# Fine-row tiles laid over the stored inputs' tiles, and small loads asked for behind the second weights

## The chip, the cores and the metric

The kernel runs on one core of one Trainium2 chip. The metric is the device time of one execution, in microseconds (us). The engines named below are TensorE (PE in the views; PEld is its weight load), VectorE (DVE), ScalarE (ACT), GpSimd (POOL) and SyncE (SP). SP, ACT and POOL also issue the DMAs.

## The reference

```python
def reference(x, coarse, attend_w, select_w, offset_w, om_w, om_b, dcn_w, dcn_b):
    # x [4, 64, 64, 256], coarse [4, 32, 32, 256], float32
    fine = group_norm(x)                                    # 32 groups of 8 channels
    coarse_up = resize(coarse, (4, 64, 64, 256), 'bilinear')
    attn = sigmoid(conv1x1(mean(fine, (1, 2)), attend_w))
    fine_cal = conv1x1(fine * (attn + 1.0), select_w)
    align = conv1x1(concat([fine_cal, coarse_up * 2.0]), offset_w)
    om = conv3x3_same(align, om_w, om_b)                    # 216 channels
    off, mask = om[..., :144], sigmoid(om[..., 144:])       # 8 groups x 9 taps
    aligned = dcn_v2(coarse_up, off, mask, dcn_w, dcn_b)    # deformable 3x3 convolution
    return x + relu(aligned) + fine_cal
```

## The kernel before

The kernel is three programs in a row, each with a list of instructions per engine written out by hand. An engine goes from one program to the next by itself; at the start of a program it waits (`entered`) only on the semaphores that the program before hands over.

**First program** (`statistics_and_weights`, lines 166 to 544). It reads x in 32 blocks of 512 pixels (512 KB each), turns each block by TensorE so that channels lie on partitions, keeps the turned block in one of three tiles `xt0` to `xt2`, counts its statistics on VectorE and stores it to `xt_d` in memory. Between blocks it multiplies the two weights `offset_w` (tile `ow`) and `om_w` (tile `omw`, nine loads, one for each tap) into 42 merged products, 6 for every 4 blocks.

- SP's queue, in order: `ident`, `ow`, the nine taps of `omw` (the second weights), four blocks of x (`chunk`), two small constants, then the other 28 blocks, each as soon as its buffer is free (lines 234 to 248).
- POOL's queue, in order: two rims of `coarse`, its first row, 256 pixels of it (`cs`), `select_w` (`sel`), 28 loads for the 216 bias values (`omb`), four loads of coordinates (lines 384 to 400); then four small clears, a wait on the nine taps, and three additions over rows of `omw` that make `mid` (lines 401 to 410). `mid` is read from the 31st product on.
- TensorE turns the first weights (`turn_weights`), and then, block by block, makes one or two products (line 273) and turns the block (line 333). After blocks 8, 12 and 16 it turns the rims, 256 pixels of `coarse` and its first row (`turn_rims`, `turn_rows`, `turn_first_row`); `turn_rows` waits until every small load but the rims and the coordinates has landed (`early.loaded`).
- ACT copies each turned block to `xt` and issues its store (lines 364 and 366).

**Second program** (`offsets_and_calibration`, lines 547 to 1167). It starts with twelve products of the coarse edges (`rim_products`, line 756), which alternate between two PSUM banks: TensorE writes one, ACT copies it to the tile `rim` (`keep_rims`, line 867). Then come the group statistics (`gate`), the first coarse products (`zb`, line 772, kept in `z`), the calibrated fine rows (`normalise`, `calibrate`) and the convolution over `fine` (line 798), 32 times. The helper `inputs_stored` waits until every block is counted and every store to `xt_d` has landed. SP calls it before it loads `xs` back from `xt_d`, and ACT, POOL and DVE call it as well, since tiles of the second program take the place in SBUF of tiles of the first. Tiles lie in the order in which they are allocated: with the order before (`fine`, `z`, `rim`, `part`), `z` and `rim` fall on `chunk` and `xt`.

**Third program** (`sample_and_project`, from line 1170). It samples and projects 64 strips; the change does not touch it.

Of the kernel before, what the change touches and what calls it, by code (L numbers as in the profile page):

```python
# [15 lines left out]
NG, NK = 8, 9  # L16
# [3 lines left out]
CH = C // 128  # L20
HP = H + 2
# [18 lines left out]
f32r = mybir.dt.float32r  # L40
# [125 lines left out]
def statistics_and_weights(nc, block, sem, lasting, x, coarse, attend_w, select_w, om_w, om_b, offset_w, ident_d, gmean_d, coords_d, ident, tables, held, xt_d,  # L166
# [9 lines left out]
    with ExitStack() as ctx:  # L176
# [35 lines left out]
        tap_loaded = [sem(f"tap_loaded{k}") for k in range(NK)]  # L212
# [19 lines left out]
        @block.sync  # L232
        def _(sp):
            sp.dma_start(ident[:], ident_d).then_inc(w_loaded, 16)
            sp.dma_start(ow[:], offset_w.rearrange("(i p) m -> p i m", p=128)).then_inc(w_loaded, 16)
            by_tap = om_w.rearrange("u v (m p) o -> (u v) p m o", p=128)
            for k in range(NK):
                sp.dma_start(omw[:, k], by_tap[k]).then_inc(tap_loaded[k], 16)
            for n in range(NBUF):
                sp.dma_start(chunk[n][:], x_v[n]).then_inc(x_loaded[n], 16)  # L240
            sp.dma_start(gmean, gmean_d).then_inc(consts, 16)
            sp.dma_start(att, attend_w.rearrange("(h p) f -> p h f", p=128)).then_inc(consts, 16)
            with sp.Fori(1, NS // NBUF) as m:
                for i in range(NBUF):

                    sp.wait_ge(x_turned, 2 * (NBUF * m + i - NBUF + 1))
                    sp.dma_start(chunk[i][:], x_v[bass.ds(NBUF * m + i, 1)].rearrange("o p t c -> (o p) t c")
                                 ).then_inc(x_loaded[i], 16)
# [132 lines left out]

        @block.gpsimd
        def _(pool):
            columns = coarse.rearrange("b h w c -> (b h) w c")
            for e in range(2):
                pool.dma_start(early.rim_raw[:, e], columns[:, (HC - 1) * e]).then_inc(early.rims_loaded, 16)
            pixels = coarse.rearrange("b h w c -> (b h w) c")
            pool.dma_start(early.first_row, pixels[0:HC]).then_inc(early.loaded, 16)
            for t in range(2):
                pool.dma_start(early.cs[:, t], pixels[HC + 128 * t:HC + 128 * t + 128]).then_inc(early.loaded, 16)  # L390
            pool.dma_start(early.sel[:], select_w.rearrange("(h p) f -> p h f", p=128)).then_inc(early.loaded, 16)
            with nc.allow_non_contiguous_dma(reason="216 bias values, once"):
                for k, t in ((k, t) for k in range(NK) for t in range(3)):
                    at, step = (2 * k + t, 2 * NK) if t < 2 else (2 * GK + k, NK)
                    for c, first, m in bias_pieces(TAPC * k + NG * t):
                        src = bass.AP(tensor=om_b.tensor, offset=at + step * first, ap=[[step, m], [1, 1]])
                        pool.dma_start(early.omb[c % OMC:c % OMC + m, c // OMC:c // OMC + 1], src).then_inc(early.loaded, 16)
            by_row = coords_d.rearrange("(j r c) n -> r j c n", j=BLK, r=4)
            for r in range(4):
                pool.dma_start(coords[32 * r:32 * r + 32], by_row[r]).then_inc(coords_loaded, 16)  # L400
            for t in cT[0] + cT[1]:
                nc.gpsimd.memset(t[:, :, :, CP:CP + 2].bitcast(f32), 0.0).then_inc(early.padded, 1)
            row = lambda dy: omw[:, 3 * dy:3 * dy + 3]
            for k in range(NK):
                pool.wait_ge(tap_loaded[k], 16)
            nc.gpsimd.tensor_tensor(mid[:, 1], row(0), row(2), ALU.add).then_inc(row_sums, 1)
            pool.wait_ge(row_sums, 1)
            nc.gpsimd.tensor_tensor(mid[:, 0], mid[:, 1], row(1), ALU.add).then_inc(row_sums, 1)
            pool.wait_ge(row_sums, 2)
            nc.gpsimd.tensor_tensor(mid[:, 1], mid[:, 1], row(1), ALU.subtract).then_inc(row_sums, 1)  # L410
# [136 lines left out]
def offsets_and_calibration(nc, block, sem, ended, counted, turned_stored, early, gate, xt_d, coarse, cpad, wf, wc, scale, shift, om_d, r_d, flag, shared, strip, tables):  # L547
# [12 lines left out]
    with ExitStack() as ctx:  # L560
# [4 lines left out]
        r = sb("r", [128, CH, 512])  # L565
        slab = [sb(f"slab{i}", [128, CH, 10, HP]) for i in range(2)]
        mix = [sb(f"mix{i}", [128, CH, 4, HP]) for i in range(2)]
        fine = [[sb(f"fine{i}_{q}", [128, 4, CH, 4, HP], f32r) for q in range(2)] for i in range(2)]
        z = sb("z", [OMC, 3, 2, NRING, VW])
        rim = sb("rim", [OMC, 6, 2, B * HC + 1])  # L570
        part = sb("part", [OMC, 2, 2, 4, VW])
        omT = [shared[0:OMC, 1024 * i:1024 * (i + 1)].rearrange("p (o y x) -> p o y x", o=2, y=8) for i in range(2)]
        ext = sb("ext", [OMC, 2, NS])
# [73 lines left out]
        def inputs_stored(e):  # L647
            e.wait_ge(*counted)
            for stored, value in turned_stored:
                e.wait_ge(stored, value)  # L650
# [193 lines left out]
        @block.scalar  # L844
        def _(act):
            entered(act)
            inputs_stored(act)
            def keep_slab(g, i):
                if known(g):
                    w(act, "mixed", 4 * (g - 1))  # L850
# [5 lines left out]
            def keep_fine(g, i):  # L856

                if known(g):
                    w(act, "conv_done", 2 * (g - 1))
                    for j in range(4):  # L860
                        w(act, "mixed", 4 * g + j + 1)
                        nc.scalar.copy(fine[i % 2][0][:, j], mix[j % 2][:]).then_inc(s["fine_hi"], 1)
# [33 lines left out]
            def keep_groups(u, i, o, dys, read=0, edged=0):  # L896
                if unit_known(u):
                    w(act, "part_term", TERMS * read)
                    w(act, "edged", edged)
                    for dy in dys:  # L900
                        keep_group(u, i, o, dy)
# [10 lines left out]
            keep_groups(0, 0, 1, range(0, 1))  # L912
            keep_slab(1, 1)
            keep_groups(0, 0, 1, range(1, 2))
            keep_fine(0, 0)
            keep_groups(0, 0, 1, range(2, 3))
            split_coarse(1, 1)
# [19 lines left out]
        @block.gpsimd  # L937
        def _(pool):
            entered(pool)
            inputs_stored(pool)  # L940

            for t in slab:
                nc.gpsimd.memset(t[:], 0.0).then_inc(s["cleared"], 1)
            nc.gpsimd.memset(rim[:, :, :, B * HC], 0.0).then_inc(s["cleared"], 1)

            def store_r(g, i):
                if known(g):
                    w(pool, "r_done", 2 * (g + 1))
                    pool.dma_start(r_d.rearrange("(h p) x -> p h x", p=128)[:, :, bass.ds(RPAD + 512 * g, 512)], r[:]
                                   ).then_inc(r_stored, 16)  # L950

            store_r(0, 0)
            store_r(1, 1)

            def batch(b):
                for n in range(SB):
                    g = b * SB + n
                    store_r(g + 2, n + 2)
            loop(pool, batch)
            pool.wait_ge(r_stored, 16 * NS)  # L960

        @block.vector
        def _(dve):
# [152 lines left out]

            gate.variances(dve)
            gate.scales(dve)
            inputs_stored(dve)
            normalise(0, 0, 0)  # L1120
            dve.wait_ge(s["cleared"], CLEARED)
            add_x(0, 0)
# [870 lines left out]
```

## Time and profile before

| | |
|---|---|
| median of three runs | 3037.21 us (3033.69 to 3037.76) |
| the profiled execution's own time | 3035.96 us |
| its span, first to last instruction | 3034.3 us |
| granted TensorE clock, mean over the span | 0.987 |

In the views of the profile, times are us from the start of the span. A row of a timeline merges instructions of one line that follow each other; in brackets stands how long the engine was idle before it and what ended that. The clock is the granted share of full speed: 1.00 is 2.4 GHz and 0.50 is 1.2 GHz.

### The profile page before, as it was taken

Reading aid. Unit: us, or ns where it says so; the run is one execution under the profiler, and the core shown is the slowest. Engines: PE = TensorE matmul, PEld = TensorE weight load, DVE = VectorE, ACT = ScalarE, POOL = GpSimd, SP = SyncE. Lnnn points to the kernel's source line nnn. Section 1 sums busy time; section 2 is a strip of 40 time slices with the busy share of each in tenths; the row PEclk is TensorE's granted clock in tenths of the full one; section 3 lists DMA queues with packets and bytes.
Section 4 is the critical chain, followed back from the end, with each engine's and each line's share of the span. In section 5 each row is a group of like instructions: output and inputs, shape, how many; then the busy total and the mean of one; then the engine's idle time right before and its main releaser. Section 6 shows DMA issues by size and latency. Waiting matters only on the chain.

```text
span 3034.3 us, 84622 instructions
## 1 busy us (share of the span) xinstructions
PE 2950.8 (97%) x33542; PEld 2592.9 (85%) x33542; DVE 2495.8 (82%) x4298; ACT 1490.5 (49%) x2776; POOL 268.7 (9%) x491
## 2 busy tenths in 40 slices
PE   7899999999999959999999999999999999999998
PEld 7889999999999948888888888888888888888887
DVE  5578888888888898888888888888888888888881
ACT  2331221221222146666666666666666666666662
POOL 4000000000000010101011010101010111101010
PEclk9899999999999979999999999999999999999999
DMA  9642442332433242223323333332222322333332
GB/s 315 233 142 44 67 87 44 67 64 44 67 64 53 33 70 56 60 67 66 77 64 58 67 58 66 74 68 58 66 66 58 81 58 63 59 65 60 66 63 53
DMA packets 452505, 226.89 MB, mean 75 GB/s; under 512 B 232244, under 2 KB 430500, under 8 KB 451956
## 3 DMA queue, kind: packets, MB, share of 16 engines
q1 hardware_dynamic: 414912, 159.66, 27.6%
q10 hardware_dynamic: 30700, 43.15, 4.2%
q0 software_dynamic: 6512, 18.73, 2.1%
q8 instruction: 273, 4.47, 0.6%
q14 instruction: 108, 0.88, 0.1%
HBM read 104.73 MB, written 72.01 MB: 58 GB/s over the span
## 4 chain that ended last, share of the span: by engine, by line
PE 62%; DVE 2%; issue 1%; POOL 0%; DMA 0%; ACT 0%; SPq 0%; POOLq 0%; DVEq 0%
PE eb L1685 34%; PE tb L1268 16%; PE vb L1290 10%; PE eb L1303 1%; PE tb L124 1%; DVE wt L1262 1%; DVE part L1067 0%; DMA rt<-r_d 0%; DVE taps_all L1248 0%; DVE taps_all L1245 0%; DVE part L1088 0%; DVE taps_all L1231 0%; DVE val L1643 0%; POOL val L1459 0%; POOL res L1488 0%
## 5 line engine op out<-in xcount | busy, mean ns | idle before, releaser
L1685 PE MATMUL eb<-val,wd 128*128 128x256 f32 (+1 forms) x4680 | 1216.7, 383 | 2.9 <-POOL gate L1481 2.9
L1273 ACT COPY wtT<-tb 128x512 f32<-128x512 f32 x1152 | 666.4, 585 | 623.2 <-PE tb L1268 621.7
L1685 PEld LDWEIGHTS eb<-val,wd 128*128 128x128 f32 x4680 | 792.6, 190 | 124.0 <-issue 60.8
L1268 PE MATMUL tb<-ident,wt 128*128 128x128 f32 x4608 | 696.0, 274 | 23.4 <-DVE wt L1262 20.4
L1262 DVE TENSOR_TENSOR wt<-taps_all 128x768 f32<-128x768 f32 x768 | 698.8, 952 | 24.3 <-PE tb L1268 21.9
L1268 PEld LDWEIGHTS tb<-ident,wt 128*128 128x128 f32 x4608 | 571.3, 141 | 132.7 <-DVE wt L1262 24.1
L798 PE MATMUL conv<-fine,wf 128*108 128x256 f32 x4464 | 565.7, 287 | 4.0 <-DVE shared L1113 4.0
L798 PEld LDWEIGHTS conv<-fine,wf 128*108 128x108 f32 x4464 | 548.3, 172 | 19.1 <-issue 14.4
L1643 DVE COPY val<-vb 128x432 f32<-128x432 f32 (+1 forms) x384 | 212.9, 554 | 256.7 <-PE vb L1290 256.4
L772 PE MATMUL zb<-cT,wc 128*108 128x272 f32 (+1 forms) x1728 | 236.3, 296 | 0.0
L772 PEld LDWEIGHTS zb<-cT,wc 128*108 128x108 f32 x1728 | 231.0, 175 | 1.0 <-issue 1.0
L893 ACT COPY z<-zb 108x238 f32<-108x238 f32 (+2 forms) x192 | 54.9, 324 | 341.5 <-PE zb L772 341.5
L1459 POOL COPY val<-val 128x12 f32<-128x12 f32 x256 | 100.6, 425 | 1322.3 <-ACT val L1545 889.4
L1545 ACT COPY val<-vb 128x432 f32<-128x432 f32 (+1 forms) x384 | 201.0, 523 | 19.7 <-PE vb L1290 8.2
L1067 DVE SCALAR_TENSOR_TENSOR part<-z,part 108x544 f32<-108x544 f32 (+2 forms) x304 | 177.6, 632 | 4.4
L1245 DVE SCALAR_TENSOR_TENSOR taps_all<-taps_all 128x1152 f32<-128x1152 f32 x128 | 173.0, 1351 | 3.9 <-ACT taps_all L1241 3.9
L1236 ACT ACTIVATE taps_all<-taps_all 128x1152 f32<-128x1152 f32 x128 | 150.4, 1175 | 36.3 <-DVE taps_all L1231 36.3
L1241 ACT ACTIVATE taps_all<-taps_all,k 128x1152 f32<-128x1152 f32 x128 | 161.7, 1263 | 0.1
L1290 PE MATMUL vb<-wtT,win 64*32 64x144 f32 x8192 | 158.2, 286 | 2.7 <-DVE val L1643 2.3
L1290 PE MATMUL vb<-wtT,shared 64*32 64x144 f32 x8192 | 157.8, 286 | 2.2 <-issue 2.2
L1290 PEld LDWEIGHTS vb<-wtT,win 64*32 64x32 f32 x8192 | 119.6, 105 | 25.3 <-issue 24.6
L1290 PEld LDWEIGHTS vb<-wtT,shared 64*32 64x32 f32 x8192 | 119.3, 105 | 23.6 <-issue 23.5
(165 smaller groups left out, 2513.7 us busy)
## 6 DMA issues: line engine op xcount, KB each, us to landing
val<-val SPq DMA_DIRECT2D x128, 396.0 KB, 3.8
held<-om_d SPq DMA_DIRECT2D x1152, 12.0 KB
chunk<-in_x SPq DMA_DIRECT2D x32, 512.0 KB, 6.1
xt_d<-xt ACTq DMA_DIRECT2D x32, 512.0 KB, 5.6
xs<-xt_d SPq DMA_DIRECT2D x32, 512.0 KB, 4.3
r_d<-r POOLq DMA_DIRECT2D x32, 512.0 KB, 6.1
rt<-r_d SPq DMA_DIRECT2D x63, 256.0 KB, 4.5
out<-ot ACTq DMA_DIRECT2D x63, 256.0 KB, 2.1
```

The lines of the kernel that those rows point to most:

```text
L772: last = nc.tensor.matmul(bank[0:OMC, 0:m * cols].rearrange("p (y x) -> p y x", y=m), wc[wp][:, h, dy, dx, OMC * o:OMC * (o + 1)], cT[i % ...
L798: last = nc.tensor.matmul(product(g, o, j), wf[wp][:, h, j, dx, OMC * o:OMC * (o + 1)], fine[i % 2][ip][:, j, h, :, dx:dx + W], start=(k = ...
L1067: last = nc.vector.scalar_tensor_tensor(out=pr(t, at, m), in0=zr(dy, place, m), scalar=factor, in1=add_to, op0=ALU.mult, op1=ALU.add)
L1241: nc.scalar.activation(tap[q], tap[q], ACT.Identity, bias=k34[:], scale=-0.5).then_inc(chain, 1)
L1245: nc.vector.scalar_tensor_tensor(out=tap[q], in0=tap[q], scalar=0.5, in1=tap[q], op0=ALU.mult, op1=ALU.max).then_inc(chain, 1)
L1262: return nc.vector.tensor_tensor(wt[b][:, PER * d:PER * (d + 1), WQ * u:WQ * (u + 1)].rearrange("p k (a b) -> p k a b", a=WIN), of_rows(0) ...
L1268: last = nc.tensor.transpose(tb[b][:, 128 * j:128 * j + 128], wt[half][:, 4 * i + j, :], ident[:])
L1273: return nc.scalar.copy(dst, src) if e == "act" else nc.vector.tensor_copy(dst, src)
L1290: last = nc.tensor.matmul(bank_of(u, v)[32 * c:32 * c + 32, :, :, at:at + 4], win[part, window(j), 32 * c:32 * c + 32], weights[:, c, :, : ...
L1545: nc.scalar.copy(val[:, 0, :, 6 * p + 2:6 * p + 6, x:x + values.shape[3]], values).then_inc(sems["kept_near"], 1)
L1643: nc.vector.tensor_copy(val[:, 1, :, 6 * p + 2:6 * p + 6, x:x + values.shape[3]], values).then_inc(sems["kept_far"], 1)
L1685: done = nc.tensor.matmul(eb[q][:, 256 * fo:256 * fo + rows], wd[:, half, k, 128 * fo:128 * fo + 128], val[:, half, k, at:at + rows // W, ...
```

## The change

Three things change.

1. In the first program, POOL's nine waits on the taps of `omw` stand ahead of its small loads, no longer behind them.
2. In the second program, the four tiles `fine` are allocated behind `z` and `rim`, so that `fine` and a part of `part` lie over `chunk` and `xt`, and `z` and `rim` over weights of the first program.
3. ACT calls `inputs_stored` ahead of its first write to `fine`, no longer at its start; POOL and DVE no longer call it. SP's call stays.

```diff
@@ -381,6 +381,8 @@
         @block.gpsimd
         def _(pool):
+            for k in range(NK):
+                pool.wait_ge(tap_loaded[k], 16)
             columns = coarse.rearrange("b h w c -> (b h) w c")
             for e in range(2):
                 pool.dma_start(early.rim_raw[:, e], columns[:, (HC - 1) * e]).then_inc(early.rims_loaded, 16)
@@ -401,8 +403,6 @@
             for t in cT[0] + cT[1]:
                 nc.gpsimd.memset(t[:, :, :, CP:CP + 2].bitcast(f32), 0.0).then_inc(early.padded, 1)
             row = lambda dy: omw[:, 3 * dy:3 * dy + 3]
-            for k in range(NK):
-                pool.wait_ge(tap_loaded[k], 16)
             nc.gpsimd.tensor_tensor(mid[:, 1], row(0), row(2), ALU.add).then_inc(row_sums, 1)
@@ -565,9 +565,9 @@
-        fine = [[sb(f"fine{i}_{q}", [128, 4, CH, 4, HP], f32r) for q in range(2)] for i in range(2)]
         z = sb("z", [OMC, 3, 2, NRING, VW])
         rim = sb("rim", [OMC, 6, 2, B * HC + 1])
+        fine = [[sb(f"fine{i}_{q}", [128, 4, CH, 4, HP], f32r) for q in range(2)] for i in range(2)]
         part = sb("part", [OMC, 2, 2, 4, VW])
@@ -844,7 +844,6 @@
         @block.scalar
         def _(act):
             entered(act)
-            inputs_stored(act)
@@ -912,6 +911,7 @@
             keep_slab(1, 1)
             keep_groups(0, 0, 1, range(1, 2))
+            inputs_stored(act)
             keep_fine(0, 0)
@@ -937,7 +937,6 @@
         @block.gpsimd
         def _(pool):
             entered(pool)
-            inputs_stored(pool)
@@ -1116,7 +1115,6 @@
             gate.scales(dve)
-            inputs_stored(dve)
             normalise(0, 0, 0)
```

The first place is the start of POOL's queue. Before, these rows stand from the loads of 256 coarse pixels to the first addition (`held` is the tile that the rims lie in):

```order
L390 DMA cs<-in_L_conv_coarse 128x256 x2
L391 DMA sel<-in_L_conv_select_w 128x2x256
L397 DMA omb<-in_L_conv_om_b 8x1 x13
L397 DMA omb<-in_L_conv_om_b 4x1 x2
L397 DMA omb<-in_L_conv_om_b 8x1 x13
L400 DMA coords<-in_coords 32x1x1162 x4
L402 MEMSET cT_0 128x18x2
L402 MEMSET cT_1 128x18x2
L402 MEMSET cT_0 128x16x2
L402 MEMSET cT_1 128x16x2
L406 ISA
L406 TENSOR_TENSOR mid<-omw 128x2592 [waits a_tap_loaded5,a_tap_loaded4,a_tap_loaded6,a_tap_loaded3,a_tap_loaded7,a_tap_loaded2,a_tap_loaded8,a_tap_loaded1,a_tap_loaded0]
```

Now the same queue starts like this:

```order
L382 UNCONDITIONAL_BRANCH [waits barrier_Pool_Activation_PE_DVE_SP_gather]
L388 DMA held<-in_L_conv_coarse 128x256 [waits a_tap_loaded5,a_tap_loaded4,a_tap_loaded6,a_tap_loaded3,a_tap_loaded7,a_tap_loaded2,a_tap_loaded8,a_tap_loaded1,a_tap_loaded0]
L388 DMA held<-in_L_conv_coarse 128x256
L390 DMA held<-in_L_conv_coarse 32x256
L392 DMA cs<-in_L_conv_coarse 128x256 x2
L393 DMA sel<-in_L_conv_select_w 128x2x256
L399 DMA omb<-in_L_conv_om_b 8x1 x13
L399 DMA omb<-in_L_conv_om_b 4x1 x2
L399 DMA omb<-in_L_conv_om_b 8x1 x13
```

The wait on the taps moved from the first addition to the first load, and everything behind it on POOL keeps its order.

The second place is ACT's passage from the first program to the second: the copies and the store of the last block, and the first copies of the edge products. Before:

```order
L364 COPY xt1<-xps2 128x512 [waits a_xt_stored1,a_counted,a_x_turned]
L364 COPY xt1<-xps3 128x512 [waits a_xt_stored1,a_counted,a_x_turned]
L366 DMA xt_d<-xt1 128x2x512 [waits a_x_kept]
L844 UNCONDITIONAL_BRANCH
L867 COPY rim<-conv1 108x128 [waits a_xt_stored1,a_xt_stored0,a_xt_stored2,a_counted,b_z_done,a_x_turned,a_merged_out]
L867 COPY rim<-cal0 108x128 [waits b_z_done]
L867 COPY rim<-conv1 108x128 [waits b_z_done]
```

Now:

```order
L366 DMA xt_d<-xt1 128x2x512 [waits a_x_kept]
L844 UNCONDITIONAL_BRANCH
L866 COPY rim<-conv1 108x128 [waits b_z_done,a_x_turned,a_merged_out]
L866 COPY rim<-cal0 108x128 [waits b_z_done]
L866 COPY rim<-conv1 108x128 [waits b_z_done]
```

The first copy of an edge product no longer waits for the stores. Further down on ACT stand the rows that took the wait over, the first casts into `fine` (`slab1` is the calibrated block, `mix` its mixed rows):

```order
L852 COPY slab1<-cal1 128x8x64 [waits b_cal_done]
L890 ACTIVATE z<-zb2,omb32 108x306 [waits b_z_done]
L890 ACTIVATE z<-zb0,omb32 108x306 [waits b_z_done]
L861 CAST fine0_0<-mix0 128x528 [waits a_xt_stored2,a_xt_stored1,b_mixed,a_xt_stored0,a_counted]
L861 CAST fine0_0<-mix1 128x528 [waits b_mixed]
L861 CAST fine0_0<-mix0 128x528 [waits b_mixed]
```

The wait moved 30 instructions down, behind the edge products, the gate and the first coarse groups.

## Rows read from the trace of the kernel before

**Rows 1.** The page's line on busy time: us, share, instructions.

```profile
PE 2950.8 (97%) x33542; PEld 2592.9 (85%) x33542; DVE 2495.8 (82%) x4298; ACT 1490.5 (49%) x2776; POOL 268.7 (9%) x491
```

**Rows 2.** Stretches: busy us by engine, granted clock, DMA share, GB/s.

```profile
500.00:1000.00 500.00, 497.79 (x3662) 463.67 (x3661) 428.90 (x768) 120.07 (x288) 13.06 (x18) 1.00 0.35 59
```

**Rows 3.** Timeline of TensorE from 0 to 62: start, us, work.

```profile
22.51 1.97 PE L333 MATMUL xps<-ident,chunk 128*128 128x128 f32 x8 [6.92 <-DMA chunk<-in_x]
...
28.75 1.04 PE L333 MATMUL xps<-ident,chunk 128*128 128x128 f32 x8
...
34.89 1.04 PE L333 MATMUL xps<-ident,chunk 128*128 128x128 f32 x8
```

**Rows 4.** Timeline from 120 to 131.5, all engines.

```profile
127.50 0.38 ACTq L366 DMA_DIRECT2D xt_d<-xt  x1
...
130.37 0.89 SPq L656 DMA_DIRECT2D xs<-xt_d  x2
...
130.47 0.27 ACT L867 COPY rim<-conv 108x128 f32<-108x128 f32 x1 [3.00 <-DMA xt_d<-xt]
...
130.79 0.98 PE L756 MATMUL conv<-cT,wc 128*108 128x128 f32 x4 [3.00 <-ACT rim L867]
```

**Rows 5.** The DMA queues from 3.4 to 22.5: q1 is SP's, q0 POOL's.

```profile
DMA packets 7245, 6.60 MB, mean 345 GB/s; under 512 B 1136, under 2 KB 6579, under 8 KB 7245
...
q1 hardware_dynamic: 6077, 5.78, 92.9%
q0 software_dynamic: 1168, 0.82, 14.9%
```

**Rows 6.** The same queues from 14.8 to 15.9.

```profile
DMA packets 518, 0.37 MB, mean 340 GB/s; under 512 B 86, under 2 KB 518, under 8 KB 518
...
q1 hardware_dynamic: 444, 0.37, 107.6%
```

**Rows 7.** DMA issues from 20 to 62 and 0 to 62: times, KB, median us to landing.

```profile
chunk<-in_x SPq DMA_DIRECT2D x12, 512.0 KB, 6.4
...
omb<-in_L_conv_om_b POOLq DMA_DIRECT2D x26, 0.0 KB, 4.7
```

**Rows 8.** Timeline of POOL from 0 to 62.

```profile
1.44 1.31 POOL L386 DMA_DIRECT2D held<-in_L_conv_coarse  x2 [0.84 <-POOLq L1983]
...
5.05 13.93 POOL L397 DMA_DIRECT2D omb<-in_L_conv_om_b  x28
...
21.48 5.73 POOL L406 TENSOR_TENSOR mid<-omw 128x2592 f32<-128x2592 f32 x1
...
33.08 5.71 POOL L410 TENSOR_TENSOR mid<-mid,omw 128x2592 f32<-128x2592 f32 x1
```

**Rows 9.** Timeline of TensorE from 58 to 100.

```profile
63.13 0.63 PE L289 MATMUL turned<-ident,cs 128*128 128x128 f32 x4 [2.24 <-DVE cT L306]
...
78.53 3.18 PE L273 MATMUL wps<-omw,owT 128*128 128x216 f32 x8
...
92.57 1.63 PE L273 MATMUL wps<-mid,owT 128*128 128x216 f32 x8
```

**Rows 10.** Timeline from 100 to 160, all engines.

```profile
141.65 0.54 PE L490 MATMUL small<-mv,held 128*128 128x8 f32 x2
...
149.95 0.17 DVE L538 SCALAR_TENSOR_TENSOR scale<-gate,rstd 128x8 f32<-128x8 f32 x1 [5.16 <-ACT gate L511]
```

**Rows 11.** DMA issues from 128 to 132.

```profile
xs<-xt_d SPq DMA_DIRECT2D x2, 512.0 KB, 4.4
```

**Rows 12.** Stretches, columns as in the second group: the clock around the programs' border.

```profile
123.00:124.00 1.00, 0.68 (x3) 0.68 (x4) 0.07 (x1) 0.00 (x0) 0.00 (x0) 0.50 1.08 414
...
138.00:140.00 2.00, 2.00 (x13) 2.00 (x13) 0.00 (x0) 0.53 (x2) 0.00 (x0) 0.50 0.00 0
...
147.00:148.00 1.00, 1.00 (x10) 1.00 (x9) 0.00 (x0) 0.49 (x2) 0.00 (x0) 1.00 0.00 0
```

**Rows 13.** A stretch in which POOL and VectorE both work.

```profile
30.00:40.00 10.00, 10.00 (x66) 9.88 (x66) 8.95 (x26) 3.69 (x7) 8.70 (x2) 1.00 0.98 318
```

## The prediction

> **What bounds the kernel now.** I read the page's busy line first: TensorE is busy 97% of the span [rows 1]. Then the stretches: from 500 to 1000 it works 497.79 us of 500 [rows 2], so in the long loops nothing that the change touches can shorten the end; only a pause of TensorE at the start can. The timeline of that start shows two pauses that belong to the edited lines.
>
> The first ends at 22.51. TensorE has made one product and waits 6.92 us for the first block of x [rows 3]. Behind it TensorE sets its own pace: the block turned at 28.75 and the one two later at 34.89 are 6.14 us apart and no row between them is preceded by a pause, so two blocks and three products take 6.14 us of TensorE's own work [rows 3]. An earlier first block moves that whole chain.
>
> The second pause lies between the programs. ACT issues the last store of `xt` at 127.50, done at 127.88, and then stands still until 130.47, released by the landing of `xt_d`. TensorE, which needs the first edge product copied out of its bank before it may write the third, pauses 3.00 us until 130.79 [rows 4].
>
> **The small loads behind the second weights.** The first block lies on SP's queue behind `ident`, `ow` and nine taps, and the queues move without a hole: 6.60 MB from 3.4 to 22.5, 345 GB/s. 0.82 MB of these are POOL's small loads [rows 5]. With the wait moved ahead they leave this stretch: 0.82 MB at 345 GB/s is **2.4 us**. Two other countings bound it. SP's 5.78 MB at the 340 GB/s of a stretch in which its queue carries practically all bytes [rows 5, 6] take 17.0 of the 19.1 us: 2.1 us saved. By packet time, POOL's 14.9 of 107.8 hundredths of 19.1 us are 2.6 us. I take the middle one. That SP's queue runs as fast alone as beside POOL's is what [rows 6] is for; if it did not, the saving would be 0.
>
> Where do these loads go? The last tap has landed by 21.48, when POOL's first addition starts [rows 8], so by 19.1 afterwards. The first block's 512 KB follow the last tap at once and take 1.5 us at 345 GB/s; POOL's first issue alone takes half of 1.31 us [rows 8], so the two overlap by 0.9 us at most, which at half the engines each would cost the block 0.4 us. From then on the small loads share the engines with the later blocks. Each of these is asked for when its buffer is free, four blocks ahead, which is 2 times 6.14, or 12.3 us; it lands after 6.4 us [rows 3, 7]. The 5.9 us of cover hold the 2.4 us that the 0.82 MB take. Without that cover TensorE would wait up to 2.4 us at one of the next blocks and the gain would be gone.
>
> POOL's queue as a whole moves from 1.44 to about 19.1, by 17.7 us. What waits for it: the last bias load was issued by 18.98 and lands 4.7 us later [rows 7, 8], so now at 41.4. `turn_rows` on TensorE waits for it, with all later products and blocks queued behind, and ACT's scaling of the bias as well. TensorE was ready for it at 63.13 less 2.24, that is 60.89 [rows 9], and 2.4 earlier now, 58.5: 17.1 us of cover. The rims are first in POOL's queue and needed after block 8. The additions end at 33.08 + 5.71 = 38.79 before [rows 8] and at 56.5 now; the first product that reads `mid` stood at 92.57 [rows 9] and comes at 90.2. All of this costs nothing as long as POOL issues at its present pace.
>
> One rule of the skill speaks against that pace. The Trainium skill (SBUF — State Buffer, Who interferes with whom) says that some VectorE instructions lock GpSimd out of a shared port for their whole length, and that GpSimd, which writes the descriptors of its own DMAs through it, then issues late. The issues do move from a stretch with an idle VectorE into one with a busy one. The trace has no issue of POOL's small loads there, but it has POOL's additions: the third takes 5.71 us, most of it in a stretch where VectorE works 8.95 of 10 us, and the first 5.73 us, ahead of it [rows 8, 13]. A busy VectorE does not stretch them. By the rows the sum stays; what the rule would make of it is the slower rival below.
>
> **The overlay and the moved wait.** `z` and `rim` no longer lie on tiles that the stores still read, so ACT's first edge copy may start when ACT is free, at 127.88. With about 0.1 us for the step it starts at 128.0 instead of 130.47: **2.5 us**. TensorE keeps about 0.5 of its 3.00 us. The bounds are 3.00, the whole pause, and 0, if another wait ended equally late; the products that ACT waits for are done by 127.8 at the latest, since TensorE then pauses for 3.00 us until 130.79 [rows 4], so I see none.
>
> Does the rest follow? From the edges on it is one chain: twelve edge products alternating with ACT's copies, the group means on TensorE at 141.65, the gate, and the scales on VectorE at 149.95, released by ACT's gate [rows 10], which the first normalisation of `xs` follows. The only thing beside it is `xs`: SP still waits for the stores, issues its load at 130.37 [rows 4], and it lands 4.4 us later [rows 11], 13 us ahead of the scales, which come at 147.5 in that count. POOL's clears of `slab` merely start earlier. The wait that ACT now has ahead of `fine` is for stores that landed by 130.37, long before the first calibrated block; it costs nothing.
>
> **The sum.** 2.4 + 2.5 = 4.9 us, both early in one chain that TensorE bounds to the end. The profiled execution took 3035.96 us: 3031.1. The median of the three runs lies 1.25 us above it: 3032.3. I forecast **3032 us**.
>
> What blurs it is TensorE's clock. At 123, among the last blocks, it stands at 1.2 GHz and at 147 at 2.4 GHz again [rows 12]. Earlier, one product at 78.53 took 3.18 us where another takes 1.63 [rows 9], about the ratio of the two levels, so a short dip that comes or goes is worth 1.6 us either way. The forecast's own range is 3029 to 3035, which also takes in the bounds of the two terms.
>
> **The rivals.**
>
> *The first gain is used up by collisions* (13%). POOL's loads slow the second to fourth block enough that TensorE waits there. For it: the DMA engines are at 0.98 of their time between 30 and 40 already [rows 13]. Against it: the 5.9 us of cover. It leaves 2.5 us: 3034.7.
>
> *The second gain is not there* (6%): the change does not do what it says because ACT finds another wait, or the gate's chain takes it back. Only 2.4 us remain: 3034.8. The row on TensorE's pause, released by ACT alone, speaks against it.
>
> *The clock rises earlier* (12%). With the pause of 3.00 us gone, the edge products from 130.79 to 141.65 [rows 4, 10] might run at 2.4 GHz. At double speed they would save 5.4 us: 3027. Against it: the clock fell at 123, ahead of the pause, and from 138 to 140 it was still at 1.2 GHz although TensorE had worked without a break since 130.79 [rows 12].
>
> *Slower: POOL issues too slowly beside VectorE* (5%). The place is `turn_rows`. POOL's 34 issues from the rims to the last bias take 17.54 us, 0.52 each [rows 8]. At an extra 0.50 each, the 17.1 us of cover are used up; from 0.65 extra the 4.9 us are lost, too, and the kernel is slower. If each waited for 1.3 us in all beyond its own time, the last would land 34 times 1.3 = 44.2 us later, 27.1 past the cover: 3032.3 + 27.1 = 3059.
>
> That leaves 64% for the forecast. A measurement of this kernel tells about 0.2%, 6 us, from no change; the forecast lies at 4.9, inside it, with about a fifth of its range beyond 6. Faster by over 0.2% (below 3031.1): 0.14 from there and 0.12 from the clock, 0.26. Slower: 0.06. The rest, 0.68, is the same. The range from 3027 to 3036 takes in the clock rival and both lost gains, and leaves out the slower one and the tails.
>
> **What would show it.** Right: TensorE's first block turned near 20.1; POOL's rims issued at about 19, its additions ending near 56.5 at 5.7 us each; no pause at `turn_rows` beyond the 2.24 us that VectorE causes; ACT's first edge copy 0.5 us after its last store is issued, and no longer released by `xt_d`; the scales near 145. Wrong: a first block still near 22.5; a new wait for `chunk` between 22 and 45; a pause at `turn_rows` released by POOL's loads; a clock of 1.00 during the edge products; or a stall behind the scales that swallows the 4.9 us before 500.

## The result, and the profile after

The changed kernel takes 3031.25 us in the median of 11 runs (3029.43 to 3033.34). The kernel before took 3037.92 us in the 11 runs beside it (3033.69 to 3039.91). The ratio is 0.9981, with an interval from 0.9972 to 0.9989: 5.8 us less, with an interval from 3.3 to 8.5 us. The forecast was 3032 us and 4.9 us less. The profiled execution took 3032.4 us (span 3030.7, clock 0.985), only 3.6 us less than that of before, and much of this section is about that difference.

The page's line on busy time, and the stretch that answers to [rows 2]:

```profile
PE 2952.9 (97%) x33542; PEld 2595.6 (86%) x33542; DVE 2494.8 (82%) x4298; ACT 1491.5 (49%) x2776; POOL 269.7 (9%) x491
```

```profile
500.00:1000.00 500.00, 497.86 (x3656) 462.88 (x3655) 428.78 (x772) 120.50 (x287) 13.09 (x18) 1.00 0.35 59
```

The loops are as they were; the difference lies ahead of them. First the DMA queues from 3.4 us to the first block, now at 19.7 (packets, MB, share of 16 engines):

```profile
DMA packets 6070, 5.80 MB, mean 356 GB/s; under 512 B 176, under 2 KB 5585, under 8 KB 6070
...
q1 hardware_dynamic: 6070, 5.80, 107.4%
```

SP's queue is alone in this stretch. It carries the same bytes as in [rows 5], in 16.3 us instead of 19.1. TensorE's timeline from 0 to 62 answers to [rows 3] and to the row of `turn_rows` in [rows 9]:

```profile
19.72 1.97 PE L333 MATMUL xps<-ident,chunk 128*128 128x128 f32 x8 [4.85 <-DMA chunk<-in_x]
...
26.21 1.04 PE L333 MATMUL xps<-ident,chunk 128*128 128x128 f32 x8
...
32.34 1.04 PE L333 MATMUL xps<-ident,chunk 128*128 128x128 f32 x8
...
60.58 0.63 PE L289 MATMUL turned<-ident,cs 128*128 128x128 f32 x4 [2.24 <-DVE cT L306]
```

The first block is turned 2.79 us earlier, the second 2.54 us earlier (the two products between them took 4.89 us, and 4.65 before) and `turn_rows` comes 2.55 us earlier. No row between has a bracket that names `chunk`, although a block now takes 7.6 us to land in the median of 12 instead of 6.4 [rows 7]. POOL's timeline shows what moved in exchange (compare [rows 8]):

```profile
19.09 1.32 POOL L388 DMA_DIRECT2D held<-in_L_conv_coarse  x2 [18.49 <-DMA omw<-in_L_conv_om_w]
...
22.71 14.00 POOL L399 DMA_DIRECT2D omb<-in_L_conv_om_b  x28
36.70 2.23 POOL L402 DMA_DIRECT2D coords<-in_coords  x4
...
39.22 5.77 POOL L406 TENSOR_TENSOR mid<-omw 128x2592 f32<-128x2592 f32 x1
...
50.86 5.71 POOL L410 TENSOR_TENSOR mid<-mid,omw 128x2592 f32<-128x2592 f32 x1
```

Now the border of the two programs, all engines from 108 to 156 (compare [rows 4] and [rows 10]):

```profile
122.87 1.31 PE L756 MATMUL conv<-cT,wc 128*108 128x128 f32 x6
...
125.09 0.38 ACTq L366 DMA_DIRECT2D xt_d<-xt  x1
125.59 0.27 ACT L866 COPY rim<-conv 108x128 f32<-108x128 f32 x1 [0.53 <-PE cal L756]
...
125.91 1.34 PE L756 MATMUL conv<-cT,wc 128*108 128x128 f32 x6 [0.65 <-ACT rim L866]
...
136.77 0.54 PE L490 MATMUL small<-mv,held 128*128 128x8 f32 x2
...
138.75 4.91 PE L772 MATMUL zb<-cT,wc 128*108 128x306 f32 x18
...
145.01 4.15 PE L772 MATMUL zb<-cT,wc 128*108 128x306 f32 x18
145.71 0.17 DVE L538 SCALAR_TENSOR_TENSOR scale<-gate,rstd 128x8 f32<-128x8 f32 x1 [5.79 <-ACT gate L511]
```

The first edge copy starts 0.50 us behind the issue of the last store, where before it stood 2.97 us behind. TensorE pauses 0.65 us instead of 3.00. The first edge copy is 4.88 us earlier than before, and so are the group means, which is as good as the forecast 4.9. But at the scales only 4.24 us are left. The coarse rows of the kernel before, from 140 on, show why:

```profile
143.62 4.27 PE L772 MATMUL zb<-cT,wc 128*108 128x306 f32 x18
...
148.54 2.88 PE L772 MATMUL zb<-cT,wc 128*108 128x306 f32 x18
...
163.76 0.60 PE L731 MATMUL turned<-ident,cs 128*128 128x128 f32 x4
```

The same 18 products took 4.27 and 2.88 us before; they take 4.91 and 4.15 now. They are the same instructions, so it is the clock. In stretches of the kernel after (the sixth number behind the length is the clock):

```profile
118.00:120.00 2.00, 1.09 (x8) 0.86 (x8) 1.69 (x4) 1.17 (x3) 0.00 (x0) 1.00 0.95 292
120.00:122.00 2.00, 1.20 (x6) 1.21 (x7) 0.53 (x1) 0.00 (x0) 0.00 (x0) 0.68 1.05 400
...
147.00:148.00 1.00, 1.00 (x6) 1.00 (x5) 0.12 (x1) 0.00 (x0) 0.00 (x0) 0.50 0.00 0
148.00:149.00 1.00, 1.00 (x9) 1.00 (x8) 0.00 (x0) 0.53 (x1) 0.00 (x0) 0.99 0.00 0
```

The clock fell about 2 us earlier, as everything did, but it rose at 148 where before it had risen between 146 and 147 ([rows 12] has it at 1.00 from 147). Work that had moved 4.9 us ahead met a rise that came later by the clock on the wall, and in this execution 2.3 us of the 4.88 were given back: the next coarse turn, at 163.76 before, stands at 161.19, a lead of 2.57 us. Whether that belongs to the change or to one execution is what half of the experiments ask.

### The profile page after: what moved, and what is told of

Same layout as the page of the kernel before. It is cut to its first block, busy times and chain, and to the rows that moved or that the text cites. A ratio compares the mean times of both kernels' runs of the same rounds, so it can differ in the third digit from the quotient of the medians.

```text
span 3030.7 us, 84618 instructions
## 1 busy us (share of the span) xinstructions
PE 2952.9 (97%) x33542; PEld 2595.6 (86%) x33542; DVE 2494.8 (82%) x4298; ACT 1491.5 (49%) x2776; POOL 269.7 (9%) x491
## 4 chain that ended last, share of the span: by engine, by line
PE 62%; DVE 2%; issue 0%; POOL 0%; DMA 0%; ACT 0%; SPq 0%; POOLq 0%; DVEq 0%
PE eb L1683 34%; PE tb L1266 16%; PE vb L1288 10%; PE eb L1301 1%; PE tb L124 1%; DVE wt L1260 1%; DVE part L1066 0%; DMA rt<-r_d 0%; DVE taps_all L1246 0%; DVE taps_all L1243 0%; DVE part L1087 0%; DVE taps_all L1229 0%; DVE val L1641 0%; POOL val L1457 0%; POOL res L1486 0%
## 5 line engine op out<-in xcount | busy, mean ns | idle before, releaser
L1266 PE MATMUL tb<-ident,wt 128*128 128x128 f32 x4608 | 696.1, 274 | 23.2 <-DVE wt L1260 20.5
L798 PEld LDWEIGHTS conv<-fine,wf 128*108 128x108 f32 x4464 | 548.3, 172 | 19.1 <-issue 14.4
```

Source lines behind the costliest of these rows:

```text
L798: last = nc.tensor.matmul(product(g, o, j), wf[wp][:, h, j, dx, OMC * o:OMC * (o + 1)], fine[i % 2][ip][:, j, h, :, dx:dx + W], start=(k = ...
L1266: last = nc.tensor.transpose(tb[b][:, 128 * j:128 * j + 128], wt[half][:, 4 * i + j, :], ident[:])
```

## The experiments

The theory: both parts shorten one chain, by the bytes that leave SP's stretch and by the wait for the last stores, and they add up; what differs from 4.9 us is where the clock falls and rises. The rivals: one part does all of it; the late loads on POOL cost something that another gain covers; the clock's later rise is a price of the change itself.

### One part alone

```diff
 # the loads alone, against the kernel before
+            for k in range(NK):
+                pool.wait_ge(tap_loaded[k], 16)
             columns = coarse.rearrange("b h w c -> (b h) w c")
...
-            for k in range(NK):
-                pool.wait_ge(tap_loaded[k], 16)
```

> Only POOL's wait on the taps is moved; tiles and the other waits stay as before. By the sum of the prediction the first block is turned about 2.4 to 2.8 us earlier than before (at 19.7 to 20.1 instead of 22.51), the lead is carried to the edge products, and the kernel ends 2.4 to 2.8 us earlier: about 3035 against 3037.9. By the rival that the overlay's gain is eaten by TensorE's clock and the loads carry the whole difference, it ends about 5.9 us earlier: 3032.

```diff
 # the overlay alone, against the kernel before
-        fine = [[sb(f"fine{i}_{q}", ...) for q in range(2)] for i in range(2)]
         z = sb("z", [OMC, 3, 2, NRING, VW])
         rim = sb("rim", [OMC, 6, 2, B * HC + 1])
+        fine = [[sb(f"fine{i}_{q}", ...) for q in range(2)] for i in range(2)]
...
-            inputs_stored(act)     # at ACT's start; now ahead of keep_fine(0, 0)
-            inputs_stored(pool)
-            inputs_stored(dve)
```

> Only the tiles' order and the three calls of inputs_stored are changed; POOL waits on the taps ahead of its additions as before. By the sum, the first block stays at 22.51 and ACT's first edge copy comes at 128.0 instead of 130.47; the kernel ends 2.5 us earlier, about 3035.4. By the rival, the clock comes up as much later as the edge products start earlier, the lead is gone behind the first calibrated block, and the kernel ends as before, 3037.9.

The loads alone gave 3033.77 us beside 3038.12, a ratio of 0.9986 (0.9977 to 0.9995): 4.3 us. Their interval, 1.5 to 7.0 us, holds both the 2.4 to 2.8 of the forecast and the rival's 5.9, so it is the overlay alone that decides between them. The overlay alone gave 3035.13, 0.9989 (0.9980 to 0.9998): 3.3 us. Each is a gain of its own, though the interval of the overlay ends only just below 1, and their sum, 7.6, agrees with the 5.8 of both within the intervals. In the loads' profile, the second pause is still there, released by the store:

```profile
121.33 0.76 PE L756 MATMUL conv<-cT,wc 128*108 128x128 f32 x6
...
127.25 0.27 ACT L867 COPY rim<-conv 108x128 f32<-108x128 f32 x1 [3.04 <-DMA xt_d<-xt]
...
127.56 1.34 PE L756 MATMUL conv<-cT,wc 128*108 128x128 f32 x6 [4.91 <-ACT rim L867]
```

Here the first edge product ran at 2.4 GHz (0.76 us for six matmuls). Then TensorE paused 4.91 us, and the next ran at 1.2 GHz (1.34). In the first profile of the kernel before, the clock had fallen ahead of them [rows 12]. In the overlay's profile the store no longer holds ACT:

```profile
128.40 0.38 ACTq L366 DMA_DIRECT2D xt_d<-xt  x1
...
129.28 0.27 ACT L866 COPY rim<-conv 108x128 f32<-108x128 f32 x1 [0.91 <-PE conv L756]
```

That pair of rows is 0.88 us apart; the product before it, at half clock, ended last. The copy stands at 129.28 and not at the 128.0 that was expected, since the last store itself was issued at 128.40 here, 0.90 us later than before: TensorE waited 1.75 and 2.45 us for the last two blocks. At the next coarse turn (163.50, and 163.76 before) 0.26 us of lead are left, so the overlay's gain rests on the run times; its profile shows only that the wait is gone.

### Where the small loads' gain comes from, and the cover of the late loads

In one kernel, the 28 bias loads, tiny ones, go ahead of the taps' wait again, so that only the bulk of POOL's bytes is moved:

```diff
 # against the kernel after: the loop over the bias pieces moves up
+            pool.dma_start(early.omb[...], src).then_inc(early.loaded, 16)
             for k in range(NK):
                 pool.wait_ge(tap_loaded[k], 16)
...
-            pool.dma_start(early.omb[...], src).then_inc(early.loaded, 16)
```

> As the changed kernel, but the 28 loads of the 216 bias values are issued ahead of the taps' wait, and only the loads with bytes behind it. If bytes set the first block (0.82 MB at 345 GB/s), it is turned at 19.7 as in the changed kernel, since the bias values are less than 1 KB. If packets set it, the many tiny packets keep a part: 0.3 to 0.5 us later, at 20.0 to 20.2. The time is then that of the changed kernel, 3031 to 3032.

It took 3031.32 us, 0.9977 (0.9967 to 0.9987), like the kernel after. Its first block stands at 19.95. The other profiled kernels that have the late loads show 19.72 to 19.97 there, those with the early loads 22.35 to 22.79, so what the bias packets cost cannot be told from scatter, and as far as these runs tell all of the gain can be had from the bulk alone.

The other kernel asks whether the 17.1 us of cover are real, by holding POOL, behind the first two rims, until 10 blocks are turned:

```diff
 # against the kernel after
                 pool.dma_start(early.rim_raw[:, e], ...).then_inc(early.rims_loaded, 16)
+            pool.wait_ge(x_turned, 20)
             pixels = coarse.rearrange("b h w c -> (b h w) c")
```

> As the changed kernel, but POOL waits behind the rims until ten blocks are turned (at about 52.2) before it issues the other small loads. Their last issue then ends 16.3 us later, at 68.6, if POOL keeps its pace of 0.50 us an issue beside a busy VectorE, and lands at 73.3; TensorE's turn of the coarse pixels starts there instead of at 60.6, 12.7 us later, and the kernel takes about 3044. If POOL is slowed by VectorE, the last landing comes later than 73.3 and the loss is larger; if TensorE has slack behind that place, the loss is smaller than 12.7.

It took 3047.36 us, 1.0030 (1.0021 to 1.0040): slower, by 16.1 us against the median of the kernel after. POOL's timeline:

```profile
52.95 0.52 POOL L391 DMA_DIRECT2D held<-in_L_conv_coarse  x1 [32.25 <-PE xps L333]
...
55.27 14.00 POOL L400 DMA_DIRECT2D omb<-in_L_conv_om_b  x28
69.26 2.23 POOL L403 DMA_DIRECT2D coords<-in_coords  x4
```

and all engines from 68 to 74:

```profile
70.38 0.20 ACT L375 ACTIVATE omb<-omb 108x2 f32<-108x2 f32 x1 [10.92 <-DMA omb<-in_L_conv_om_b]
71.43 0.38 POOL L405 MEMSET cT<- 128x36 f32 x4
...
71.84 0.69 DVE L306 SCALAR_TENSOR_TENSOR cT<-turned,cT 128x512 fp32r<-128x512 f32 x1 [11.54 <-POOL cT L405]
...
72.67 1.09 PE L289 MATMUL turned<-ident,cs 128*128 128x128 f32 x4 [13.88 <-DVE cT L306]
```

POOL's bias loads are issued 32.6 us later than in the kernel after, and `turn_rows` comes at 72.67 instead of 60.58. That is a loss of 12.1 us, so some 20 us of the delay were hidden. This is not the 17.1 us that the forecast counted to the landing of the loads: they had landed by 70.38, when ACT scales the bias. What ended last is a path that the prediction's list of waiters leaves out: POOL's four clears, behind the coordinates, release VectorE's row (L306), and that releases TensorE. In the kernel after the clears end at 39.25 and VectorE's row starts at 59.76, which is 20.5 us of cover, the 20 us measured here. POOL's work is hidden in the kernel after because it is early enough, and not because nobody waits for it. The rest of the 16.1 us falls behind that row, where after a pause of 13.88 us the turn runs at half clock; the time is 3 us above the expected 3044.

### The kernel before against itself

> The kernel before once more, with a profile of its own. Its time is that of before, within the interval: 3038. The question is its profile: if where the clock falls and rises changes from one execution to the next, the first calibrated block's coarse turn (163.76 in the first profile) lies up to 2 to 3 us elsewhere although the first block (22.51) and the first edge copy (130.47) lie where they did, and the difference of two single profiles says less than the difference of the medians. If it does not, all three stand within 0.3 us of the first profile.

It gave 3036.61 beside 3037.36 us, 1.0001 (0.9992 to 1.0010). The first block stood at 22.35 and the first edge copy at 129.94, so a point of this chain scatters by about half a microsecond between executions. The clock scatters more:

```profile
123.70 0.76 PE L756 MATMUL conv<-cT,wc 128*108 128x128 f32 x6
...
130.26 1.34 PE L756 MATMUL conv<-cT,wc 128*108 128x128 f32 x6 [5.22 <-ACT rim L867]
...
163.04 0.60 PE L731 MATMUL turned<-ident,cs 128*128 128x128 f32 x4
```

Here the clock fell at 128, during the pause, where in the first profile of the same kernel it fell at 123, ahead of the edges; it rose at 145 instead of 146. So with the same code it can fall before or behind the first two edge products. From the first edge copy to the next coarse turn it is 33.10 us here and was 33.29 in the first profile. The kernel with the bias ahead answers the same question for the kernel after, since the two differ only in the order of POOL's first loads:

```profile
125.63 0.27 ACT L866 COPY rim<-conv 108x128 f32<-108x128 f32 x1 [0.53 <-ACT xt L364]
...
159.08 0.60 PE L731 MATMUL turned<-ident,cs 128*128 128x128 f32 x4
```

Its first edge copy stands where that of the kernel after does (125.59), and its coarse turn 2.11 us earlier. So most of the 2.3 us that the kernel after gave back can be scatter between executions. A part may still be a price of the change, and nothing here settles it: the same stretch takes 33.10 to 33.29 us in the three profiles that keep ACT's early wait for the stores (the loads alone: 33.16), and 33.45 to 35.60 in the four without it whose pauses are not filled and whose edges lie where they did (bias ahead, loads late 34.17, overlay alone 34.22, after).

### The clock held

A product that nothing reads, written to a bank that is free at that time, is put into three of TensorE's pauses: behind the third last block, behind the second last one, and two ahead of the third edge product.

```diff
 # against the kernel after
+        def fill():
+            nc.tensor.matmul(small[:], ident[:], early.sel[:].rearrange("p h f -> p (h f)"), start=True, stop=True)
...
                     turn_x(NBUF * m + i)
+                    if NBUF * m + i in (NS - 3, NS - 2):
+                        fill()
...
+                    if q == 2:
+                        for _ in range(2):
+                            gate.fill()
                     w(pe, "z_out", q - 1)
```

> As the changed kernel, with products into an unused bank that nothing reads: one behind each of the blocks 30 and 31 (in the pauses for chunk) and two ahead of the third edge product. If pauses of TensorE are what lowers the clock there and this keeps it at 2.4 GHz, the edge products stand 0.60 us apart, as the first two did in the runs of the loads alone and of the bias ahead, not 1.08: ten of them save 4.8 us, the first coarse groups some 2 to 3 us more, against at most 1 us for the added work: about 3024 to 3026. If the clock falls whatever TensorE does in the pauses, the added products cost 1.0 us in the blocks and 3.4 less 0.7 ahead of the third edge product: about 3034.

3022.86 us beside 3037.36, 0.9959 (0.9946 to 0.9973): 12.5 us against the kernel before, more than twice what the change gives by itself. Its five runs spread from 3018.96 to 3027.58 and the profiled one is the fastest, so the clock need not have been held in all of them. From 115 to 156:

```profile
122.49 1.93 PE L325 MATMUL small<-sel,ident 128*128 128x512 f32 x4
...
125.10 0.78 PE L763 MATMUL conv<-cT,wc 128*108 128x128 f32 x6 [0.69 <-ACT rim L873]
...
126.29 0.74 PE L763 MATMUL conv<-cT,wc 128*108 128x128 f32 x6
...
126.86 0.74 PE L763 MATMUL cal<-cT,wc 128*108 128x128 f32 x6
```

and over a stretch of 40 us:

```profile
116.00:156.00 40.00, 38.09 (x243) 30.72 (x242) 16.46 (x41) 18.65 (x41) 3.93 (x5) 1.00 0.50 163
```

The edge products run at 2.4 GHz, 0.57 us apart instead of 1.08, and the clock is 1.00 over the whole stretch (0.66 in the kernel after). The next coarse turn stands at 151.13, 10.1 us ahead of the kernel after, although the first edge copy (124.78) is only 0.8 us ahead.

To ask whether the change is worth the same with the clock held in both kernels, the kernel before gets the same products, five ahead of its third edge product, since its pause is longer:

```diff
 # against the kernel before; fill() and the two behind the blocks as above
+                    if q == 2:
+                        for _ in range(5):
+                            gate.fill()
                     w(pe, "z_out", q - 1)
```

> The kernel before, with the products that nothing reads: one behind each of the blocks 30 and 31, and five ahead of the third edge product, where TensorE pauses longer than in the changed kernel. With the clock held at 2.4 GHz in both, the difference of this kernel to the changed one with filled pauses is what the change moves by itself: 2.4 to 2.8 us at the first block and 2.5 us at the first edge copy, 4.9 to 5.3 us in all. The changed one with filled pauses took 12.5 us less than before by the ratio, so this one should take 7 to 8 us less than before, about 3030. If the whole of what the fill gave belongs to the change (a shorter pause that can be filled), it is near 3037 instead.

3027.39 us beside 3037.56, 0.9969 (0.9956 to 0.9981): 9.4 us, more than the 7 to 8 expected. Its rows at the border:

```profile
130.66 0.27 ACT L875 COPY rim<-conv 108x128 f32<-108x128 f32 x1 [3.00 <-DMA xt_d<-xt]
...
130.98 0.79 PE L764 MATMUL conv<-cT,wc 128*108 128x128 f32 x6 [0.55 <-ACT rim L875]
```

Here the wait for the store is as long as before, while TensorE is full and the clock stays at 1.00 from 116 to 156. Between this kernel and the filled kernel after, the first block differs by 2.91 us (22.79 and 19.88), the first edge copy by 5.88 (130.66 and 124.78) and the next coarse turn by 5.93 (157.06 and 151.13). With the clock held nothing is given back up to there. The whole times of the two say less: by their ratios they differ by 3.0 us, and the intervals overlap.

### More of it, and the edges in the blocks' tail

Two further products in each of the pauses at `turn_rows` and `turn_first_row`:

```diff
 # against the kernel with filled pauses
         def turn_rows(pe):
             pe.wait_ge(early.loaded, EARLY)
+            for _ in range(2):
+                fill()
...
         def turn_first_row(pe):
+            for _ in range(2):
+                fill()
             pe.wait_ge(early.c_lo, 1)
```

> The changed kernel with filled pauses and two more such products in each of the pauses ahead of the first coarse pixels and the first row (2.2 and 2.3 us). If those pauses lower the clock near 76, filling the second one saves the product at 2.95 us in place of 1.63 and the block at 1.54 in place of 1.04, about 1.8 us: 3021 against 3022.9. If the added products push the two turns back, it costs up to 1 us each: 3024.

3022.16 us (3020.54 to 3024.86) beside 3037.56, 0.9946 (0.9933 to 0.9960): 16.4 us, the lowest median here. All its runs lie below all runs of the filled kernel before (3025.96 to 3030.18) on the same chip, by 5.2 us in the median. Against the kernel with fewer products, run on another chip, the medians differ by 0.7 us, so the additional ones are not shown to bring more. Its profile shows why the two come out alike: the product at 76.05 takes 1.73 us, where it takes 2.95 in the kernel after, so the second added pair did keep the clock there; but in this execution the clock was at half from 131 to 134, and the first coarse group took 4.21 us instead of 2.87.

The last kernel adds no product and removes the reason for the pauses: three edge products behind each of the last four blocks, on TensorE and on ACT, and the first coarse group ahead of the group means.

```diff
 # against the kernel after
-            for m in range(NS // NBUF):
+            for m in range(NS // NBUF - 1):
...
+                    if q % 3 == 0:
+                        gate.turn_x(NS - 4 + q // 3)
                     w(pe, "z_out", q - 1)
...
             rim_products()
-            gate.group_means(pe)
             w(pe, "z_out", RIMS)
-            gate.group_variances(pe)
-            pe.wait_ge(*counted)
             coarse_groups(0, 0, 0, range(0, 1))
+            gate.group_means(pe)
+            gate.group_variances(pe)
```

> As the changed kernel, but the twelve edge products stand in threes behind each of the last four blocks, on TensorE and on ACT, and the first coarse groups stand ahead of the group means. If what ACT's early copies gave was bounded by the last stores (ACT copies the last two blocks only when a store has freed their tile) and TensorE's pauses there are free, the edge products disappear into them: the last one is done near 128 in place of 136.8, and the kernel ends 6 to 9 us earlier than the changed one, 3022 to 3025. If the edges only push the last blocks and their stores back by their own length, the lead is small: 3029 to 3032, and the load of xs behind the last store comes 5 us or more later than 128.

3024.67 us beside 3037.36, 0.9957 (0.9944 to 0.9971): 13.1 us. TensorE and ACT from 115 to 145:

```profile
118.67 0.27 ACT L874 COPY rim<-conv 108x128 f32<-108x128 f32 x1 [0.51 <-PE cal L762]
...
129.52 2.90 PE L778 MATMUL zb<-cT,wc 128*108 128x306 f32 x18 [0.35 <-ACT rim L874]
...
134.94 1.87 PE L505 MATMUL small<-mfine,held 128*128 128x4 f32 x8 [1.08 <-DVE mfine L539]
136.67 4.79 PE L778 MATMUL zb<-cT,wc 128*108 128x306 f32 x18
```

The edges lie among the blocks at full clock, and the first coarse group takes 2.90 us. Then the gate makes TensorE pause for 0.93 and 1.08 us, the clock falls, and the second group takes 4.79. So real work can do what the empty products do, but only as far as it reaches; how much of the 13.1 us is clock and how much is pauses filled is not separated.

## Why the prediction was right

**The small loads.** Forecast 2.4 us, with bounds of 2.1 and 2.6. The first block came 2.79 us earlier, and in all profiled kernels with the late loads it stands at 19.72 to 19.97 against 22.35 to 22.79, so the term was too small and its upper bound was passed. What failed is the rate: the count took 345 GB/s, the mean of both queues together, or the 340 GB/s of one stretch of 1.1 us, in which 74 of the 518 packets were still not SP's [rows 6]. Alone, SP's queue moved its 5.80 MB at 356 GB/s, which is 16.3 us, 2.8 less than 19.1. Up to the first block, the other profiles with early loads show 346 to 350 GB/s, those with all of them late 352 to 357.

**Its cover.** Held where it was needed. No wait for `chunk` appeared, `turn_rows` still pauses 2.24 us for VectorE, the additions end at 56.57 (forecast 56.5). One number moved: blocks land in 7.6 us instead of 6.4, so the cover of 5.9 us shrank to 4.7. The prediction's list of who waits for POOL lacks the four clears, which the kernel with the loads held longer showed to be the last to hold TensorE; they had 20.5 us of cover. The rival of collisions is refuted for the run shown.

**POOL beside VectorE.** The additions take 5.77 and 5.71 us, the 28 issues 14.00, in a stretch in which VectorE works 10.31 of 14.00 us:

```profile
22.70:36.70 14.00, 14.00 (x85) 13.68 (x84) 10.31 (x33) 4.30 (x8) 14.00 (x30) 0.91 1.02 336
```

Before, the 28 issues took 13.93 us. VectorE worked 3.66 of these, so it was less busy there; the prediction calls it idle. The slower rival needed an extra 0.65 us for each issue and got less than 0.01. What the Trainium skill (SBUF — State Buffer, Who interferes with whom) says of some VectorE instructions, that they lock GpSimd out for their whole length, did not show in this stretch, and no run here shows it. The kernel with the loads held longer adds little: its 28 issues took 14.00 us, too, but VectorE worked only 4.30 us beside them.

**The overlay.** Forecast 2.5 us. The first edge copy stands 0.50 us behind the last store's issue instead of 2.97: 2.47 us. The release by `xt_d` is gone, TensorE keeps 0.65 us of its pause (forecast 0.5), and the rival that the gain isn't there has against it the time of the overlay alone (0.9989, its interval ending at 0.9998). The two terms as measured, 2.41 of lead at the last store and 2.47 here, are the 4.88 us at the first edge copy. That these meet the forecast 4.9 so closely is in part luck: the first term was 0.39 us too small, and 0.38 us that the forecast did not count were lost between the first block and the last store.

**The chain behind it.** Forecast: the 4.9 us run through to the end, in a chain that TensorE bounds, with 1.6 us of blur by the clock. Here the working was too simple. At the last two blocks TensorE waits 0.98 and 1.15 us for `chunk` (1.05 and 1.08 before) and ACT 2.45 and 0.77 us for stores (2.44 and 0.65 before); these waits moved along with the chain, but the forecast does not name them. The group means kept 4.88 us, but the clock rose later and the next coarse turn had 2.57. Blur was counted as one dip in the first program; the larger one is the rise behind the gate. That the clock is what took it back is shown by the filled pair, where nothing is lost up to the coarse turn. That it is no price of the change is not shown: by the bias ahead most of it can be scatter, the profiles without the early wait leave up to 2.5 us open, and the median gained 5.8 us where one profiled pair gained 3.6. The rival that the clock rises earlier did not come true; the edges ran at 1.2 GHz from 122.87 on, and the clock did not rise although TensorE worked without a pause from 125.91 to 136.

What stays open is how much of the 5.8 us is lead and how much is clock: the two terms measure 4.9 in the profiles shown, and 5.9 where the clock is held, and the interval from 3.3 to 8.5 holds both. Why the clock falls ahead of the edges in some executions and behind them in others, of the same kernel too, was not tried beyond filling the pauses.

## What to carry to other kernels

Take a transfer's rate from a stretch in which its queue is alone, and long enough; the mean of two queues, one of them with tiny packets, understated it by 3%. A wait for a store that guards only the place of a tile can be moved by choosing which tile takes that place; look for a writer that comes late. And before a pause of a few microseconds on TensorE is shortened, look at the clock on both sides of it: here to fill three pauses of the kernel before with products that nothing reads gave 9.4 us (5.8 to 13.4), and to shorten two waits 5.8 (3.3 to 8.5), so it was worth at least about as much.

## What the runs showed of the hardware that was not expected

- In the overlay alone, twelve edge products, 72 matmuls of 128 columns without a pause from 127.86 on, stayed at 1.2 GHz for 13 us; in the kernel after, the last ten did so for 11 us. The same products stayed at 2.4 GHz where the pauses ahead of them had been filled (1.08 and 0.57 us apart).
- In the kernel after, the clock was lost for about 27 us (121 to 148) behind two pauses of 0.98 and 1.15 us; in the loads alone it outlasted two of 1.00 and 1.16 us and fell in the next one, of 4.91. Filling these pauses (two rows of 1.02 us, two matmuls each, and one of 1.93 us with four) kept it at 2.4 GHz.
- POOL's issue of small loads had the same pace beside a busy VectorE as beside a less busy one: 28 took 14.00 us with VectorE at work for 10.31 of them, and 13.93 us with 3.66.
- With POOL's 1168 packets gone from the stretch, SP's queue moved 356 GB/s instead of 303 (5.78 MB in 19.1 us).
